# One table and gated output weights in the state-space layer, all conditioning projections at the front, and a new engine order, in a seven-stage transformer kernel

### What does this kernel compute?

```python
# stage s5 (state space), c = condition of the batch element
shift_a, scale_a, gate_a, shift_ff, scale_ff, gate_ff = split(c @ Wm + bm, 6)
u  = ln(x) * (1 + scale_a) + shift_a
Lam_bar = exp(Lam * dt);  B_bar = ((Lam_bar - 1) / Lam) * (B_re + 1j * B_im)
xs = scan(x_t = Lam_bar * x_{t-1} + B_bar @ u_t)             # 64 complex states, 256 steps
x  = x + gate_a * (2 * real(C @ xs) + D_diag * u)
# stage ff0: 256 -> 1024 -> 256
scale_c, shift_c = split(c @ Wc + bc, 2)
h  = (ln(x) * (1 + scale_c) + shift_c) * (1 + scale_ff) + shift_ff
x  = x + gate_ff * (gelu(h @ W1 + b1) @ W2 + b2)
# then: gat (graph attention with 20 keys, uses c @ W_self[D:]), ssm and ff2
# (silu(c) @ ada_w gives their shift, scale and gate), att (softmax attention) and ff3
# (c @ film_w gives their scale and shift)
```

### What does the change do?

- `gate_a` moves into the first group of projections. The output weights of s5 are multiplied by its row for each batch element (`s5_gated`), and the diagonal of the skip path by `gate_a` (`s5_skips`).
- TensorE adds X into the output bank by a product with the identity (`s5_open`). ScalarE then copies the bank to X (`s5_result`), and the statistics of the ff0 norm are read from the bank. `s5_update` is gone.
- One table `wave` serves before and after the scan; the factor B_bar has of Lam goes into the output weights (`s5_scaled`, `s5_outputs`).
- All five groups of projections go through one PSUM bank (PS[4]) and stand in the front, ahead of the first matmul of ff0, with all gate rows (PS[5]). film1_scale moves from group 3 to group r. Column constants and condition come in one load, and wmod_2, wmod_3 and w_qpart are loaded ahead of the later weight pieces.
- Matmuls on a zero tile are added at nine places of the front (18 in all, after 10 instead of 14 at the start and in place of 3) and at eight places of ssm and ff2 (16 in all).
- The order of calls is new on every engine, in all stages. The part of the diff that concerns the front, and an extract from ssm:

```diff
-MOD = ["shift_a", "scale_a",
-       "shift_ff", "scale_ff", "scale_c", "shift_c", "gate_a", "gate_ff",
+MOD = ["shift_a", "scale_a", "gate_a",
+       "shift_ff", "scale_ff", "scale_c", "shift_c", "gate_ff", "film1_scale",
        "shift_msa", "scale_msa", "shift_mlp", "scale_mlp", "gate_msa", "gate_mlp",
-       "film1_scale", "film1_shift", "film2_scale", "film2_shift"]
+       "film1_shift", "film2_scale", "film2_shift"]
 MOD_AT = {name: K * n for n, name in enumerate(MOD)}
 NMOD = K * len(MOD)
-MOD_GROUPS = [("a", 0, 1, QUADS), ("r", MOD_AT["shift_ff"], 3, QUADS), ("2", MOD_AT["shift_msa"], 3, QUADS),
-              ("3", MOD_AT["film1_scale"], 2, QUADS), ("q", NMOD, 1, K)]
+MOD_GROUPS = [("a", 0, 2, 3), ("r", MOD_AT["shift_ff"], 3, QUADS), ("2", MOD_AT["shift_msa"], 3, QUADS),
+              ("3", MOD_AT["film1_shift"], 2, 3), ("q", NMOD, 1, K)]
...
             load(X[:, 0:T, :], xv[:, 0:T, :], L["x0"])
+            load(first[:, :], A["first"], L["small"])
+            load(wmod_a[:, :, :], A["wmod_a"], L["wmod_a"])
+            load(s5_b[:, :, :, :], A["s5_b"], L["s5_b"])
+            load(X[:, T:NT, :], xv[:, T:NT, :], L["x1"])
+            load(s5_c[:, :, :], A["s5_c"], L["s5_c"])
+            load(wmod_r[:, :, :], A["wmod_r"], L["wmod_r"])
+            load(wmod_2[:, :, :], A["wmod_2"], L["wmod_2"])
             load_bias()
-            load(cond[:, :, :], A["cond"], L["cond"])
-            load(cols[:, :], A["cols"], L["small"])
-            load(X[:, T:NT, :], xv[:, T:NT, :], L["x1"])
-            load(wmod_a[:, :, :], A["wmod_a"], L["wmod_a"])
-            load(s5_c[:, :, :], A["s5_c"], L["s5_c"])
-            load(s5_b[:, :, :, :], A["s5_b"], L["s5_b"])
-            load(wmod_r[:, :, :], A["wmod_r"], L["wmod_r"])
             load_piece(0)
-            load_adj(1)
+            load(wmod_3[:, :, :], A["wmod_3"], L["wmod_3"])
+            load(w_qpart[:, :, :], A["w_qpart"], L["w_qpart"])
             load_piece(1)
             load_piece(2)
-            load(w_qpart[:, :, :], A["w_qpart"], L["w_qpart"])
             load_piece(3)
...
-            def s5_diagonal():
+            def s5_diagonal(b):
                 act.wait_ge(consts_done, 4)
+                act.wait_ge(s5["skip"], 1)
                 for k in range(K):
-                    act.activation(s5_diag[:, k, :], ident[:, :], ACT.Copy, scale=col("D_diag", k))\
+                    act.activation(s5_diag[:, b, k, :], ident[:, :], ACT.Copy, scale=skip[:, k, b:b + 1])\
                        .then_inc(s5_diag_ready, 1)
-            def s5_outputs():
+            def s5_result(b):
+                for t in range(T):
+                    act.wait_ge(norm_step[b], steps_before("ff0") + t + 1)
+                act.activation(X[:, T * b:T * (b + 1), :].rearrange("p t d -> p (t d)"), OUT[b][:, :], ACT.Copy)\
+                   .then_inc(x_ready[b], T)
+            def s5_scaled():
                 act.wait_ge(L["s5_c"], 16)
-                act.activation(s5_out[:, 0, :], s5_c[:, 0, :], ACT.Copy, scale=col("out_sign")).then_inc(s5_out_ready, 1)
-                act.activation(s5_out[:, 1, :], s5_c[:, 1, :], ACT.Copy, scale=-2.0).then_inc(s5_out_ready, 1)
+                act.wait_ge(kappa_ready, 1)
+                for i in range(2):
+                    act.activation(s5_ca[:, i, :], s5_c[:, i, :], ACT.Copy, scale=kappa[:, 7 + i:8 + i]).then_inc(s5_out_scaled, 1)
...
+            def zeros(dst, n, start=True):
                 for _ in range(n):
-                    pe.matmul(dst, quiet[:, 0:P], quiet[:, :], start=True, stop=True)
+                    pe.matmul(dst, quiet[:, 0:P], quiet[:, :], start=start, stop=start, skip_group_check=True)
             def first_warm(n):
                 pe.wait_ge(quiet_ready, 1)
-                keep_warm(PS[2][:, :], n)
+                zeros(PS[2][:, :], n)
+            def front_warm(n):
+                pe.wait_ge(quiet_ready, 1)
+                zeros(PS[2][:, :], n)
+            def ssm_warm(n):
+                pe.wait_ge(vp_row_ready, 1)
+                zeros(PS[5][:, :], n)
...
             def gate_rows(i):
-                pe.wait_ge(mod_ready, (GROUP["r"] if i < 2 else GROUP["q"]) + 1)
-                if i:
-                    pe.wait_ge(gates_ready, i)
+                pe.wait_ge(mod_ready, GROUP[("a", "r", "2", "2")[i]] + 1)
+                if i == 1:
+                    pe.wait_ge(s5["gout"], B)
+                if i > 1:
+                    pe.wait_ge(gates_ready, i - 1)
...
+            def s5_open(b):
+                pe.wait_ge(consts_done, 4)
+                for t in range(T):
+                    wait_x(pe, "s5", T * b + t)
+                    pe.matmul(OUT[b][:, t * D:(t + 1) * D], ident[:, :], X[:, T * b + t, :], start=(t == 0), stop=False,
+                              skip_group_check=True)
             def s5_in_mm(b):
                 if b == 0:
                     pe.wait_ge(L["s5_b"], 16)
-                    pe.wait_ge(s5_diag_ready, K)
                 pe.wait_ge(s5["hT"], K * (b + 1))
                 for i in range(2):
-                    group(PS[2 + b][:, i * NTOK:(i + 1) * NTOK],
+                    group(XT[b][:, i * NTOK:(i + 1) * NTOK],
                           [(s5_b[:, i, k, :], hT[:, b, k, :]) for k in range(K)], s5["bu_psum"] if i else None)
+            def s5_skip(b):
+                pe.wait_ge(s5_diag_ready, K * (b + 1))
+                pe.wait_ge(s5["hT"], K * (b + 1))
                 for t in range(T):
                     for k in range(K):
                         pe.matmul(OUT[b][:, t * D + k * P:t * D + (k + 1) * P], hT[:, b, k, t * P:(t + 1) * P],
-                                  s5_diag[:, k, :], start=(t == 0 and k == 0), stop=False, skip_group_check=True)
+                                  s5_diag[:, b, k, :], start=False, stop=False, skip_group_check=True)
...
-            first_warm(14)
+            first_warm(10)
+            front_warm(2)
+            front_warm(2)
+            mod_rows_a()
+            front_warm(2)
+            front_warm(2)
+            mod_columns("a")
             transposes("s5", 0)
-            mod_rows_a()
+            front_warm(2)
             transposes("s5", 1)
-            mod_columns("a")
-            keep_warm(PS[2][:, :], 3)
+            s5_open(1)
+            gate_rows(0)
             s5_in_mm(0)
+            s5_open(0)
+            s5_skip(0)
+            front_warm(2)
+            front_warm(2)
             mod_rows_r()
+            front_warm(2)
             transposes("s5", 2)
+            mod_columns("r")
             transposes("s5", 3)
-            mod_columns("r")
+            s5_out_mm(0)
+            mod_rows_2()
+            gate_rows(1)
+            mod_columns("2")
             s5_in_mm(1)
-            gate_rows(0)
-            s5_out_mm(0)
-            s5_out_mm(1)
-            gate_rows(1)
+            gate_rows(2)
+            mod_rows_3()
             transposes("ff0", 0)
             transposes("ff0", 1)
-            up("ff0", 0, 3, ("hi",), first=True)
+            gate_rows(3)
+            mod_columns("3")
+            front_warm(2)
+            mod_rows_q()
+            s5_skip(1)
+            mod_columns("q")
+            s5_out_mm(1)
             up("ff0", 0, 0, ("hi",), first=True)
+            up("ff0", 0, 0, ("h_lo", "w_lo"), last=True)
...
-            mod_rows_2()
-            mod_columns("2")
-            mod_rows_3()
-            mod_columns("3")
-            mod_rows_q()
-            mod_columns("q")
-            gate_rows(2)
-            gate_rows(3)
...
+            def s5_table():
+                dve.wait_ge(trig_ready, 1)
+                lam_links(ts(fine[:, :, :], trig[:, 0:2, :], col("state_sign")))
+                grid = [P, 2, STEP, STEP]
+                for i, of in ((0, trig[:, 1:3, :]), (1, fine[:, :, :])):
+                    ins = dve.tensor_tensor(part[:, i, :, :].rearrange("p i (c f) -> p i c f", f=STEP),
+                                            trig[:, 3:5, :].unsqueeze(3).broadcast_to(grid),
+                                            of.unsqueeze(2).broadcast_to(grid), ALU.mult)
+                lam_links(ins)
+                dve.tensor_tensor(wave[:, :, :], part[:, :, 0, :], part[:, :, 1, :], ALU.add).then_inc(wave_table, 1)
             def s5_weights():
                 dve.wait_ge(trig_ready, 1)
                 dve.wait_ge(mag_ready, 1)
-                sf_cf, cf_msf = trig[:, 0:2, :], trig[:, 1:3, :]
                 lam_links(stt(kp(0, 3).unsqueeze(2), trig[:, 0:3, 1:2], mag[:, 0:1], const("unit").unsqueeze(2), ALU.mult, ALU.add))
                 lam_links(ts(kp(3, 2), kp(0, 2), lam_inv[:, 1:2]))
                 lam_links(stt(kp(5, 2), kp(1, 2), lam_inv[:, 0:1], kp(3, 2), ALU.mult, ALU.add))
-                lam_links(ts(kp(7, 2), kp(5, 2), col("state_sign")), ts(fine_tmp[:, 0:2, :], sf_cf, kp(6)))
-                lam_links(stt(fine[:, 0:2, :], cf_msf, kp(5), fine_tmp[:, 0:2, :], ALU.mult, ALU.subtract),
```

(171 more changed lines are left out.)

282 lines of the change are left out of this document (134 added, 148 removed).

### What does the profiler show before the change?

How to read it: one execution, slowest core, us unless ns; L and a number is a source line. 1 busy time by engine, 2 the same in 40 slices (tenths; PEclk the granted TensorE clock), 3 DMA queues, 4 the chain that set the end, 5 groups by cost and what they waited for, 6 DMA issues and landing times.

```text
span 175.3 us, 3027 instructions; the slowest of 8 cores (173.5 to 175.3 us)
## 1 busy us (share of the span) xinstructions
PE 155.9 (89%) x1108; PEld 135.9 (78%) x1108; DVE 117.3 (67%) x301; ACT 98.6 (56%) x210; POOL 50.2 (29%) x47
## 2 busy tenths in 40 slices
PE   5669888499999999997988599899979997999994
PEld 1235576397899999997887587589967996999993
DVE  0777999773598887789897655584784463841251
ACT  2362420869987646464063474796638718890850
POOL 7101050770535050960416515015110060100000
PEclk9965999879989999999999999999999998999999
DMA  3999999800715603003900000000000000000011
GB/s 90 195 313 304 323 364 323 305 6 15 290 36 204 239 4 120 0 4 84 396 4 0 0 0 0 0 4 0 0 0 6 0 2 0 4 0 0 4 60 60
DMA packets 5214, 16.46 MB, mean 94 GB/s; under 512 B 816, under 2 KB 1840, under 8 KB 4816
## 3 DMA queue, kind: packets, MB, share of 16 engines
q1 hardware_dynamic: 5200, 16.27, 28.0%
HBM read 15.74 MB, written 0.52 MB: 93 GB/s over the span
## 4 chain that ended last, share of the span: by engine, by line
PE 70%; DVE 16%; issue 5%; ACT 4%; DMA 2%; POOL 1%; SPq 0%; DVEq 0%; ACTq 0%; POOLq 0%
PE bank L1002 17%; PE bank L1039 17%; PE bank L818 9%; PE bank L831 6%; PE bank L852 3%; PE bank L834 3%; DVE xn L1420 2%; PE bank L866 2%; DMA cols<-in_cols 2%; PE bank L1183 2%; PE bank L1057 2%; PE bank L1148 2%; PE bank L936 2%; DVE stats L1575 1%; PE bank L1065 1%
## 5 line engine op out<-in xcount | busy, mean ns | idle before, releaser
L499 POOL TENSOR_TENSOR w_lo_ff<-w_ring,w_hi_ff 128x1024 fp32r<-128x1024 f32 x10 | 24.3, 2434 | 28.7 <-ACT w_hi_ff L590 28.7
L656 ACT ACTIVATE g_hi<-bank,cols 128x256 fp32r<-128x256 f32 x40 | 17.1, 493 | 11.1 <-PE bank L1002 11.1
L1610 DVE TENSOR_TENSOR g_lo<-bank,g_hi 128x512 fp32r<-128x512 f32 x20 | 13.5, 687 | 13.0 <-ACT bank L659 12.8
L506 POOL TENSOR_TENSOR rstd<-var_eps,half_neg 128x2 f32<-128x2 f32 x12 | 8.3, 691 | 48.2 <-DVE var_eps L1419 30.3
L1039 PE MATMUL bank<-w_hi_ff,g_hi 128*128 128x256 f32 x80 | 20.2, 287 | 0.1
L1039 PE MATMUL bank<-w_lo_ff,g_hi 128*128 128x256 f32 x80 | 19.8, 282 | 0.0
L659 ACT ACTIVATE bank<-bank,cols 128x256 f32<-128x256 f32 x40 | 16.8, 477 | 0.0
L1039 PEld LDWEIGHTS bank<-w_hi_ff,g_hi 128*128 128x128 f32 x80 | 15.2, 190 | 0.6 <-ACT g_hi L656 0.5
L1002 PE MATMUL bank<-h_hi,w_hi_ff 128*128 128x256 f32 x80 | 14.3, 313 | 1.5 <-ACT h_hi L631 1.4
L1039 PEld LDWEIGHTS bank<-w_lo_ff,g_hi 128*128 128x128 f32 x80 | 15.2, 190 | 0.0
L852 PE MATMUL bank<-ident,xn 128*128 128x128 f32 x48 | 8.9, 301 | 6.4 <-DVE xn L1420 6.3
(11 more groups left out here) (221 smaller groups left out, 381.6 us busy)
## 6 DMA issues: line engine op xcount, KB each, us to landing
w_ring<-in_piece SPq DMA_DIRECT2D x13, 512.0 KB, 5.4
wmod_r<-in_wmod_r SPq DMA_DIRECT2D x1, 1536.0 KB, 12.5
wmod<-in_wmod SPq DMA_DIRECT2D x1, 1536.0 KB, 19.7
wmod<-in_wmod SPq DMA_DIRECT2D x1, 1024.0 KB, 23.5
adj<-in_adj SPq DMA_DIRECT2D x2, 440.0 KB, 17.5
X<-in_x SPq DMA_DIRECT2D x2, 256.0 KB, 5.2
wmod_a<-in_wmod_a SPq DMA_DIRECT2D x1, 512.0 KB, 7.8
w_gat_k<-in_w_gat_k SPq DMA_DIRECT2D x1, 512.0 KB, 22.4
```

The costliest lines, as they stand in the source:

```text
L499: pool.tensor_tensor(piece(w_lo, i), w_ring[:, i % RING, 0:PIECES[i][2]], piece(w_hi, i), ALU.subtract).then_inc(w_lo_ready, 1)
L506: pool.tensor_tensor(rstd[:, own], var_eps[:, own], half_neg[:, :], ALU.pow).then_inc(rstd_ready[b], 1)
L656: act.activation(g_hi[b][:, 2 * j + i, :], bank[:, i * NTOK:(i + 1) * NTOK], MLPS[n][1], bias=col(f"{n}_b1", 2 * j + i)).then_inc(g_ready[ ...
L1610: dve.tensor_tensor(g_lo[b][:, 2 * j:2 * j + 2, :].rearrange("p m n -> p (m n)"), PS[2 + u][:, :], g_hi[b][:, 2 * j:2 * j + 2, :].rearrang ...
```

### How fast was the old version?

| what | value |
|---|---|
| median of three executions | 177.7 us (176.78 to 178.84) |
| profiled execution | 177.11 us, span of its slowest core 175.3 us |
| spans of the eight cores | 173.5 to 175.3 us |
| granted TensorE clock, mean of a core | 0.962 to 0.979 of full speed |
| TensorE matmuls, busy | 155.9 us (89% of the span) |
| VectorE busy | 117.3 us (67%) |
| ScalarE busy | 98.6 us (56%) |
| GpSimd busy | 50.2 us (29%) |
| chain that ended last | PE 70%, DVE 16%, issue 5%, ACT 4%, DMA 2% |

### What did the forecast say?

The prediction took the front as bound by VectorE and short waits, with TensorE back to back from the first ff0 matmul. From 177.7 us it took 3.5 (front) and 3.5 (ff0): 170.7, stated as 170.5 us, range 166 to 176.5.

### What happened to the run time?

Run time went down by 3.3%.

The changed kernel took 171.87 us (171.27 to 173.01, 9 runs) against 178.02 us for the kernel before beside it: ratio 0.967, 95% interval 0.963 to 0.971. A repeat on another chip gave 170.28 us (169.92 to 170.65, 4 runs) against 176.96 us, ratio 0.961 (0.952 to 0.969). In some executions of the experiments two or four of the eight cores ran at a granted clock near 0.83 for most of the time; the ratios and the times of the experiments leave such executions out, and the lengths leave such cores out.

A forecast was written before the change was run, and what follows sets the result against it.

The forecast's parts named there:

- The first ff0 product starts 3.5 us earlier.: Front: with work taken off VectorE and a wait filled, the first ff0 product starts at about 30.5 us, not 33.95.
- VectorE's side of the sum: Front: 4.8 us leave VectorE (addition to X, one phase table), some 3 us join (output weights, conditioning out of ff0).
- the 2.9 us for the two additions to X: Front: VectorE time for adding to X, both batch elements, which the change removes.
- the 2.78 us of "issue" at 22.75 us: Front: a wait of 2.78 us before the second batch element's scan, which was said to be fillable.
- Inside ff0 4.8 us of projections leave, of which 3.5 us are kept.: ff0: TensorE loses row products, two gate rows and transposes, about 4.8 us; 3.5 us of it counted as gain.
- the cut to 3.5 us: ff0: only 3.5 of 4.8 us counted, because VectorE and ScalarE are then close to binding.
- The late stages bring no gain and no loss.: Late stages: the zero matmuls in ssm and the new order taken as no gain and no loss.
- The rival: Front and gat: earlier conditioning loads and 4.8 us of projections delay, new order adds waits; about 180 us (slower: 0.07).

### Why the time fell as much as predicted, and by another way

The forecast was 170.5 us, and 171.87 us was measured, but that the numbers are so near is luck: two of its steps missed and one was sized too small. The front was forecast 5.9 us too short, the gain in ff0 1.2 us too small (2.9 us on a second chip) and that of the late stages 2.5 us too small, and these errors largely cancelled. Lengths are medians over the cores. The front is the stretch from the start to the first ff0 product.

**The main cause of the measured gain** is that ff0, where TensorE is back to back, lost the projections of the condition and became 4.7 us shorter (6.4 us on a second chip), while the front, where TensorE had been idle for 5.8 us, took them up and became only 2.4 us longer. The second cause is the late order: the stretch from gat to ff2 became 2.5 us shorter.

**"The first ff0 product starts 3.5 us earlier."** This step failed. It starts 2.4 us later (35.7 us after 33.2). The sum counted what leaves and joins VectorE and left out what joins TensorE. In the chain of waits through the front of the changed kernel these are 3.05 us of moved row products, 3.8 us of matmuls on zeros, 1.7 us for adding X by products with the identity, and two more gate rows of 0.44 us each. From 9 us to the first ff0 product TensorE's busy time rose from 18.6 to 26.0 us, and its idle time could give back only 5.0 us of that: it fell from 5.8 to 0.8 us. VectorE's busy time fell from 21.0 to 19.6 us, but it was no longer the limit.

VectorE's side of the sum was too large as well. With the projections put back into ff0 and the rest of the change kept, the front still took 33.6 us, and 31.6 and 32.0 us on the two cores that kept the full clock. Two terms were read wrongly from the trace of the kernel before. Of the 2.9 us for the two additions to X, 2.24 us belong to the second one, which starts at 32.96 us, after the norm of the first batch element, and holds up no first ff0 product. And the 2.78 us of "issue" at 22.75 us was not a wait that could be filled: it was VectorE's product of the scanned states with `wave`, 2.92 us instead of 0.69, beside a GpSimd subtraction. Core 5 of the kernel before:

```profile
22.64 2.42 POOL L499 TENSOR_TENSOR w_lo_ff<-w_ring,w_hi_ff 128x1024 fp32r<-128x1024 f32 x1 [5.44 <-ACT w_hi_ff L590]
22.68 2.92 DVE L1650 TENSOR_TENSOR s_zz<-s_zst,s_wave 128x512 f32<-128x512 f32 x1
27.42 0.69 DVE L1650 TENSOR_TENSOR s_zz<-s_zst,s_wave 128x512 f32<-128x512 f32 x1
```

In the changed kernel this product takes 0.68 us, but VectorE's normed rows of ff0 take 2.88 us beside the same subtraction. So the delay moved and did not go.

**"Inside ff0 4.8 us of projections leave, of which 3.5 us are kept."** The mechanism was right and the size too small: the cut to 3.5 us had no row behind it. ff0 went from 32.6 to 26.2 us on a chip that kept the full clock, and to 27.9 us where the granted clock fell to 0.81 for 15 to 18 us from about 41 us. Four cores of the kernel before had a half-clock stretch of 3.4 us as ff0 began; on the other four ff0 took 32.2 to 32.6 us, so this explains little of the 6.4 us. At full clock all 4.8 us were kept. Two waits of TensorE, 1.2 us for the rounded input and 0.6 us for its rest on one core, went too, so TensorE had not been quite back to back in ff0. With only the projections put back, ff0 took 33.6 us and the front shortened by 1.4 to 3.0 us on cores with a full clock there. The last product then ended 5.2 us later, and 6.2 us later on cores at full clock. That is what the move is worth with the new s5 around it; up to about 1 us of it may be where the test put the projections.

**"The late stages bring no gain and no loss."** This step failed as well. From gat to ff2 the kernel became 2.5 us shorter. With the late order of before put back alone, without the zeros there, it took 175.31 us, and that part 4.2 us longer than the 58.0 us of the changed kernel: about 2.6 us by the order and 1.7 us because TensorE, after waiting 1.77 us for normed rows, ran ssm's first products at half clock. The new order fills that gap with other products: TensorE's waits from gat to ff2 fell from 4.6 to 1.0 us on one core. How much of it is the order and how much the zeros in ssm wasn't tried.

**The rival: the loads and the 4.8 us of projections delay the first ff0 product, and the new order adds waits in gat, about 180 us.** The first half came in part: the first product did come later, by 2.4 us, but over TensorE's own work and not by a wait for these loads, as the chain shows none behind the first weights. The second half did not: the new order took waits away. With the kernel before and only the projections and their loads moved to the front, the front took 41.5 us and the kernel 185 us. Part of that is the placing of a GpSimd weight piece of 2.36 us ahead of the ff0 norm, and a half-clock stretch of 10.2 us. With the new s5 and the new order around it the front took 35.7 us. And the new s5 and its order alone, with the projections and the late order as before, ended 3.6 us later than the kernel before, of which 1.7 us go with a half clock in gat to ff2 that only three cores of the kernel before had. So as they were tried here neither half pays by itself, and the projections go to the front at a small cost together with the new s5 and its order. Whether the s5 arithmetic or the new order of the front makes the room isn't shown; the two weren't taken apart.

### What carries over to other kernels?

Work moved off a saturated stretch is a gain only as far as the place it goes to has idle time on the same engine, so the sum for that place needs the engine's idle time there (5.8 us here) beside all that joins it, fillers and identity products too. Before a long "issue" piece of a chain is counted as a wait, look in the timeline whether an instruction of the engine runs through it. Here, as tested, relieving the engine that bound the front brought no gain until other work was put into the gaps. A wait of 1.8 us on TensorE was followed by a half clock that cost 1.7 us more, so such a gap is worth filling; the 14 matmuls on zeros in the front cost about 1 us, so products that have to run anyway are the first choice, though the two kinds of filling weren't compared in one place.

### What did the runs show of the hardware?

- The granted clock of 0.81 from about 41 us came on all eight cores in the first profile of the changed kernel, after more than 30 us of TensorE with little pause, and lasted 15 to 18 us; TensorE's work went on without a gap when it rose again. It cost ff0 1.7 us (27.9 against 26.2). The same kernel on another chip had none of it. The Trainium skill, "TensorE: Matmul & The Clock Gate", section "Seeing it yourself", tells of a 13/16 clock that takes a whole die when three of its cores run dense matmuls, and holds while the load lasts. The level agrees with the traces. That a whole die falls together holds for cores 0 to 3 there (all 15.1 us), but not always: in the kernel before, cores 4 and 5 had it at 47 to 51 us while the other cores of their die had the full clock, and in the kernel with the projections back in ff0 two cores of a die were at 0.81 from about 38 us to the end and the other two not. That it holds with the load doesn't agree either: here it ended under the same load, and the measurement decides.
- Half clock followed a wait: the half-clock stretches that begin between 93 and 107 us appeared only in the four kernels where TensorE waits 1.8 us there for ssm's normed rows. The wait is on all of their cores, the half clock on three, five, seven and eight of eight. In the four kernels with the new late order, which lack the wait, no core had one there.
- VectorE's normed rows of ff0 took 2.88 us for two operations of 128 x 256, beside GpSimd's 2.37 us subtraction of a weight piece. The same two operations took 0.73 us while GpSimd was idle. VectorE on core 5 of the changed kernel:

```profile
17.59 0.73 DVE L1465 TENSOR_SCALAR xn<-X,mv,rstd 128x256 f32<-128x256 f32 x2
...
26.08 2.88 DVE L1465 TENSOR_SCALAR xn<-X,mv,rstd 128x256 f32<-128x256 f32 x2
```

  and GpSimd on the same core:

```profile
26.45 2.37 POOL L493 TENSOR_TENSOR w_lo_ff<-w_ring,w_hi_ff 128x1024 fp32r<-128x1024 f32 x1 [1.34 <-ACT w_hi_ff L591]
```

  The Trainium skill, "GPSIMD Engine Reference", section "1. Specifications", says that the two engines share SBUF interfaces and contend for some VectorE instructions. The trace agrees, with 2.15 us more for the pair. In the addition to X of the kernel before the mean of 1467 ns hides the same: one of its two took 2241 ns, beside a GpSimd subtraction of 2.40 us, and the other 693.
